# Attention states, biases and weight parts moved between stages, and five batches in the second attention

### What is the reference?

```python
x = x + attn_a(layernorm(x))   # linear attention with decay, 16 heads of 16, blocks of 64
x = x + ffn(layernorm(x))      # D = 256, HID = 1024
x = x + attn_b(layernorm(x))   # random-feature attention across heads, 16 q and 8 kv heads
x = x + ffn(layernorm(x))      # the same weights again
# attn_a, for each block of a head, S is the state carried between blocks:
scores = (q @ k.T) * intra_decay
o = scores @ v + (q * q_decay) @ S
S = blk_decay * S + (k * k_decay).T @ v
# ffn:
w = (q4 - 7.5) * repeat(scale, 64) + lora_a @ lora_b          # for up and for down
y = relu(x @ w_up + b_up) @ w_down + b_down
# attn_b, per position, with qp, kp = [sin(p), cos(p)] of the normalised, rotated q, k:
kv = einsum("bhsf,bhsd->bsfd", kp, v); o = einsum("bhsf,bsfd->bhsd", qp, kv)
```

### Which lines change?

- There are six score buffers in place of four, and the sums of the states use other banks, so that the products of the values do not wait for them. State 0 and state 2 are made by one GpSimd operation each from a flag table that ScalarE writes; the additions for states 1 and 3 are gone, and TensorE adds one product more for each of the four uses instead.
- VectorE multiplies score groups 8 to 11 before the first residual, and not around the first norm. TensorE does value groups 10 and 11, their states, the first scale of a down part and all four bias products around that norm. In the second feed-forward the bias products stand before the norm's transposes.
- Ten filler matmuls are taken out around the first attention and norm, and four of the nine before the last norm are replaced by the bias products.
- The low parts of the second attention's weights, and parts 4 to 7, have other places. The others' norm stands behind the fourth hidden group.
- The second attention's batches have 4, 4, 3, 3 and 2 heads of keys in place of four times 4, and its last two heads are multiplied at half width.

```diff
+PROBS = 6
...
         WARM_START, WARM_LAST = 2, 9
-        K_HALVES = [(0, HKV // 2), (HKV // 2, HKV)]
+        BATCHES = [(0, 0, 4), (0, 4, 8), (1, 0, 3), (1, 3, 6), (1, 6, 8)]
...
-            pool.wait_ge(s["state_aged"], 1)
-            pool.tensor_tensor(state[:, 1], state[:, 1], u_own, ALU.add).then_inc(s["states_made"], 1)
+            def first_state(sl, raw, flag):
+                pool.tensor_tensor(state[:, sl], raw, flagged[:, flag:flag + 1, :].broadcast_to([P, KT, P]), ALU.mult).then_inc(s["states_made"], 1)
+            pool.wait_ge(s["flagged"], 2)
+            pool.wait_ge(s["state_chain"], STATE_SUMS)
+            first_state(0, raw_oth[:], 1)
             pool.wait_ge(s["out_hi"], 1)
             pool.tensor_tensor(out_lo[:], out_f[:], low(out_hi[:]), ALU.subtract).then_inc(s["out_lo"], 1)
-            pool.wait_ge(s["state_aged"], 2)
-            pool.tensor_tensor(state[:, 2], state[:, 2], cst[:, C_BLOCK:C_BLOCK + P].unsqueeze(1).broadcast_to([P, KT, P]),
-                               ALU.mult).then_inc(s["states_made"], 1)
+            first_state(2, raw_own, 0)
...
-            pool.tensor_tensor(state[:, 3], state[:, 3], u_oth, ALU.add).then_inc(s["states_made"], 1)
             up_low(1)
             up_low(2)
+            wb_low(0)
+            wb_low(1)
             pool.wait_ge(s["xn1"], 2)
...
             up_low(3)
-            for i in range(3):
+            for i in range(4):
                 down_low(i)
-            pool.wait_ge(s["xn1o"], 1)
-            wb_low(0)
-            down_low(3)
-            wb_low(1)
             pool.wait_ge(s["x1_ready"], 3)
...
                 ins.then_inc(s["state_aged"], 1)
-            act.wait_ge(s["state_chain"], STATE_FIRST)
+            act.wait_ge(s["states_made"], 1)
             aged(1)
...
-                if i >= 4:
-                    dve.wait_ge(s["pv_done"], i - 3)
+                if i >= PROBS:
+                    dve.wait_ge(s["pv_done"], i - PROBS + 1)
                 times_decays(dve, i).then_inc(s["probs_ready"], 1)
...
             assert st.n == STATE_SUMS
-            st.wait(dve)
-            st.done(dve.scalar_tensor_tensor(out=state[:, 0], in0=raw_oth[:], scalar=cst[:, C_FIRST + 1:C_FIRST + 2], in1=blocks,
-                                             op0=ALU.mult, op1=ALU.mult))
-            assert st.n == STATE_FIRST
             for i in range(4, 8):
...
             attended_low(0)
+            for i in range(8, 11):
+                decayed(i)
             attended_low(1)
+            decayed(11)
             def statistics(name, src, t, n):
...
             dve.wait_ge(s["xb0"], 2)
-            decayed(8)
             for t in range(2):
...
                 statistics("x1_ready", x1[t], t, t + 1)
-            inverse_std(2, range(2), lambda: decayed(9))
+            inverse_std(2, range(2), lambda: part_scaled(3))
             normalise("1", x1, range(2))
-            decayed(10)
-            decayed(11)
+            part_whole(3)
             split_lo("1", KT, slice(0, OWN), features(O[0]))
-            part(3)
             dve.wait_ge(s["dn_in"], 16)
+            attended_low(2)
+            attended_low(3)
             part(4)
...
             part(5)
-            attended_low(2)
-            attended_low(3)
+            part(6)
             hidden_rest(dve, "0", 1)
-            part(6)
+            part(7)
+            hidden_rest(dve, "0", 2)
             residual(2)
+            hidden_rest(dve, "0", 3)
             statistics("x1_ready", x1[2], 2, 3)
-            def behind_third():
-                hidden_rest(dve, "0", 2)
-                part_scaled(7)
-            inverse_std(3, range(2, 3), behind_third)
+            inverse_std(3, range(2, 3))
             normalise("1o", x1, range(2, 3))
-            part_whole(7)
-            hidden_rest(dve, "0", 3)
             dve.wait_ge(s["table2_in"], 16)
...
+                t, k0, k1 = BATCHES[i]
+                dve.wait_ge(s["sq_sin"], i + 1)
                 dve.tensor_reduce(mix_of(t, k0, k1), difference_of(t, k0, k1), AX.X, ALU.add).then_inc(s["mix_sums"], 1)
...
+            for i in range(len(BATCHES)):
+                mixes(i)
+                mixes_turned(i)
             for n, r in enumerate(MIXED_ORDER):
...
                 pe.wait_ge(s["probs_ready"], i + n)
-                if i == 0:
-                    pe.wait_ge(s["state_chain"], STATE_SUMS)
                 for par in range(2):
...
             def from_states(sls, g):
-                pe.wait_ge(s["states_made"], 1 if sls[0] < 2 else 3)
+                first, u = sls[0], u_own if sls[0] < 2 else u_oth
+                pe.wait_ge(s["state_chain"], STATE_SUMS)
                 pe.wait_ge(s["q_dec"], 2)
-                for sl in sls:
-                    ins = pe.matmul(pv_out(sl, g), state[:, sl, g, :], q_dec[:, g, QSLICE[sl]], start=False, stop=sl == sls[-1])
+                pe.matmul(pv_out(first + 1, g), u[:, g, :], q_dec[:, g, QSLICE[first + 1]], start=False, stop=False)
+                pe.wait_ge(s["states_made"], 1 + first // 2)
+                pe.matmul(pv_out(first, g), state[:, first, g, :], q_dec[:, g, QSLICE[first]], start=False, stop=False)
+                pe.wait_ge(s["state_aged"], 1 + first // 2)
+                ins = pe.matmul(pv_out(first + 1, g), state[:, first + 1, g, :], q_dec[:, g, QSLICE[first + 1]], start=False, stop=True)
                 ins.then_inc(s["o_ready"], 1)
+            def up_biases(groups):
+                for i in groups:
+                    pe.matmul(U[i][:, :], bias_r[:, i * P:(i + 1) * P], ones_r, start=True, stop=False)
             scores(2)
             scores(3)
-            keep_busy(T[0], 2)
             values(0, 2)
...
             from_states((0, 1), 0)
+            for f in range(4, 8):
+                scores(f)
             values(6, 2)
             from_states((0, 1), 1)
-            for f in range(4, 8):
-                scores(f)
             pe.wait_ge(s["dequantised"], 3)
             pe.wait_ge(s["out_lo"], 1)
+            for kt in range(KT):
+                pe.wait_ge(s["o_hi"], kt + 1)
+                for t in range(2):
+                    out_by_high(A_OUT[t][:, 0:D], kt, t, out_hi, out_lo)
+            pe.wait_ge(s["o_lo"], 2)
             for t in range(2):
-                for kt in range(KT):
-                    pe.wait_ge(s["o_hi"], kt + 1)
-                    out_by_high(A_OUT[t][:, 0:D], kt, t, out_hi, out_lo)
-                if t == 0:
-                    pe.wait_ge(s["o_lo"], 2)
                 out_by_low(A_OUT[t][:, 0:D], t, out_hi).then_inc(s["attn_out"], 1)
-            keep_busy(O[0], 2)
+            values(8)
+            values(9)
+            from_states((2, 3), 0)
             pe.wait_ge(s["x1_ready"], 2)
             part(3)
-            values(8)
-            keep_busy(O[0], 4)
-            values(9)
-            from_states((2, 3), 0)
+            values(10)
+            values(11)
+            from_states((2, 3), 1)
+            part_scale(4)
+            pe.wait_ge(s["bias_r"], 1)
+            pe.wait_ge(s["probs_ready"], 12)
+            up_biases((0, 1))
             transposes("1", O[0], (0, 1), 0)
-            keep_busy(O[1], 2)
-            def up_biases(groups):
-                for i in groups:
-                    pe.matmul(U[i][:, :], bias_r[:, i * P:(i + 1) * P], ones_r, start=True, stop=False)
+            up_biases((2, 3))
             def up_first(k, n_hi):
-                up_biases((0, 1))
                 feat_by_high([up_out(n_hi, m) for m in range(2)], up_hi, up_lo, [0, P], slice(0, OWN), f"hi{k}", KT, first=False)
...
-            pe.wait_ge(s["probs_ready"], 12)
             up_first("1", "0")
+            part_product(4)
             up_first_low("1", "0")
-            part_scale(4)
             up_block("0", 2)
-            part_product(4)
+            part_scale(5)
             up_block("0", 3)
-            values(10)
-            values(11)
-            from_states((2, 3), 1)
-            part(5)
-            up_biases((2, 3))
+            part_product(5)
             pe.wait_ge(s["up_lo"], 4)
             up_block("0", 4)
-            up_block("0", 5)
-            part(6)
+            part_scale(6)
             pe.wait_ge(s["o_lo"], 4)
             tok(A_OUT[2][:, 0:D], oT_hi, oT_lo, tile(2), out_hi, out_lo, 0, D).then_inc(s["attn_out"], 1)
+            part_product(6)
+            up_block("0", 5)
+            part(7)
             up_block("0", 6)
-            part_scale(7)
             up_block("0", 7)
-            part_product(7)
-            pe.wait_ge(s["x1_ready"], 3)
             for m in range(6):
...
                 down("0", 0, m)
-            for m in range(4):
+            pe.wait_ge(s["x1_ready"], 3)
+            for m in range(2):
                 down("0", 1, m)
-            others_transposes()
             pe.wait_ge(s["dn_lo"], 4)
...
                 down("0", 0, m)
-            for m in range(4, HT):
+            others_transposes()
```

(113 more changed lines are left out.)

36 lines of the change are left out of this document (15 added, 21 removed).

### What did one profiled run look like?

The page is one execution under the profiler, slowest core; times in us unless marked ns, Lnnn a source line. Parts: engine busy times, 40 slices in busy tenths (PEclk is TensorE's granted clock), DMA queues, the critical chain, the costliest instruction groups (busy, mean ns, idle before and its releaser), DMA issues.

```text
span 99.0 us, 2204 instructions; the slowest of 8 cores (96.5 to 99.0 us)
## 1 busy us (share of the span) xinstructions
PE 89.4 (90%) x872; PEld 77.9 (79%) x872; DVE 68.7 (69%) x167; ACT 50.6 (51%) x121; POOL 40.9 (41%) x41
## 2 busy tenths in 40 slices
PE   0989797999989999999998799999999997999980
PEld 0436686868757968899997787999989995999980
DVE  0497249998889799886999784796999366354301
ACT  5037559999971521174955054457699415324000
POOL 7002491896959784155558704800492000000000
PEclk9999999999999999999999999999999999999998
DMA  1889999998000300000000011000000000000011
GB/s 17 256 210 293 304 295 184 246 374 335 35 0 6 110 0 0 7 0 0 0 0 0 7 26 27 0 0 0 10 0 0 7 0 0 0 0 7 0 53 53
DMA packets 3034, 7.08 MB, mean 71 GB/s; under 512 B 464, under 2 KB 1360, under 8 KB 2768
## 3 DMA queue, kind: packets, MB, share of 16 engines
q1 hardware_dynamic: 3024, 6.94, 23.9%
HBM read 6.54 MB, written 0.26 MB: 69 GB/s over the span
## 4 chain that ended last, share of the span: by engine, by line
PE 57%; DVE 11%; DMA 11%; ACT 10%; SPq 3%; issue 3%; POOL 3%; DVEq 0%
DMA attending<-lora 11%; PE quad L1491 4%; PE bank L1060 4%; PE bank L1062 4%; PE bank L1061 4%; ACT decay L536 4%; PE bank L1265 4%; PE bank L1076 4%; PE quad L1462 3%; PE bank L1274 2%; PE quad L1228 2%; ACT q_alone L560 2%; DVE dn_f L808 2%; PE quad L1060 2%; PE quad L1061 2%
## 5 line engine op out<-in xcount | busy, mean ns | idle before, releaser
L1060 PE MATMUL bank<-dn_hi,h_hi 128*128 128x256 f32 x40 | 11.5, 288 | 0.9 <-POOL dn_lo L461 0.9
L1062 PE MATMUL bank<-dn_lo,h_hi 128*128 128x256 f32 x40 | 11.2, 279 | 0.0
L1061 PE MATMUL bank<-dn_hi,h_lows 128*128 128x256 f32 x40 | 11.2, 279 | 0.0
L358 DVE SCALAR_TENSOR_TENSOR h_lows<-quad,h_hi 128x512 fp32r<-128x512 f32 x10 | 6.8, 684 | 4.1 <-ACT h_hi L617 4.1
L408 POOL TENSOR_TENSOR qkv_lo<-qkv_f,qkv_hi 128x256 fp32r<-128x256 f32 x6 | 5.2, 882 | 10.6 <-ACT qkv_hi L524 8.2
L617 ACT ACTIVATE h_hi<-quad 128x512 fp32r<-128x512 f32 x10 | 5.8, 596 | 7.2 <-PE quad L1062 3.6
L507 ACT ACTIVATE rs_t<-mv,eps 128x2 f32<-128x2 f32 (+1 forms) x7 | 2.1, 295 | 12.7 <-DVE mv L759 4.0
L1060 PEld LDWEIGHTS bank<-dn_hi,h_hi 128*128 128x128 f32 x40 | 7.5, 188 | 1.2 <-POOL dn_lo L461 1.1
L1076 PE MATMUL bank<-cst 128*128 128x128 f32 (+1 forms) x56 | 8.4, 284 | 0.0
L294 DVE TENSOR_TENSOR attending<-quad,decay 128x512 f32<-128x512 f32 x12 | 7.6, 683 | 0.7 <-PE quad L1228 0.4
L1076 PEld LDWEIGHTS bank<-cst 128*128 128x128 f32 x56 | 7.1, 191 | 0.6 <-issue 0.3
(11 more groups left out here) (217 smaller groups left out, 270.4 us busy)
## 6 DMA issues: line engine op xcount, KB each, us to landing
up_f<-up_q SPq DMA_DIRECT2D x1, 1024.0 KB, 13.0
dn_f<-dn_q SPq DMA_DIRECT2D x1, 1024.0 KB, 16.3
qkv_f<-wqkv SPq DMA_DIRECT2D x2, 384.0 KB, 6.8
attending<-lora SPq DMA_DIRECT2D x1, 768.0 KB, 10.6
xin<-x SPq DMA_DIRECT2D x2, 256.0 KB, 3.3
qkv_f<-wb SPq DMA_DIRECT2D x1, 512.0 KB, 7.3
row<-rows SPq DMA_DIRECT2D x1, 448.0 KB, 14.8
cst<-table SPq DMA_DIRECT2D x1, 320.0 KB, 7.4
```

The lines of the kernel that those rows point to most:

```text
L358: dve.scalar_tensor_tensor(out=dst, in0=ps, scalar=0.0, in1=low(h_hi[:, ms, cols_]), op0=ALU.max, op1=ALU.subtract).then_inc(s[f"h_lo{k}"], 1)
L1060: pe.matmul(ps, a_hi, b_hi, start=start, stop=False)
L1061: pe.matmul(ps, a_lo, b_hi, start=False, stop=False)
L1062: return pe.matmul(ps, a_hi, b_lo, start=False, stop=stop)
```

### What were the times without the change?

| | before |
|---|---|
| time, median of 3 runs | 101.0 us (100.3 to 102.3) |
| the profiled execution's own time | 101.02 us |
| its span on the slowest core (the 8 cores) | 99.0 us (96.5 to 99.0) |
| TensorE busy | 89.4 us, 90% |
| VectorE busy | 68.7 us, 69% |
| ScalarE busy | 50.6 us, 51% |
| GpSimd busy | 40.9 us, 41% |
| TensorE and VectorE busy, 30 to 35 us | 5.00 and 4.24 us |
| 35 to 40 us | 4.72 and 4.52 us |
| 40 to 50 us | 10.00 and 8.39 us |
| 50 to 55 us | 4.11 and 4.89 us |
| 80 to 85 us | 4.47 and 3.67 us |

### What did the forecast say?

TensorE's queue was taken to bound the kernel from first norm to second attention, with latency the limit around the norm. Gains of 3.3 us less 0.9 us charged gave 2.4 us, so 98.6 us, range 96.7 to 100.9 us.

### Did it help?

The kernel now needs 3.0% less time.

The changed kernel took 97.69 us (median of 4 runs, 97.39 to 99.17) beside 100.72 us for the kernel before (100.3 to 102.3): a ratio of 0.9703, with a 95% interval of 0.963 to 0.9776. It is faster by 3.0%. Runs over 1.5% above the fastest of the same kernel are left out of the ratios, here the 102.3 and the 99.17 us.

The account below looks back on a forecast made before the run.

Parts of the forecast that it names:

- Work moved into the norm's hole: Around the first norm: the last two value groups, their states and the first biases move there, 1.5 us off TensorE's chain.
- the first biases: First feed-forward's bias products, moved to the norm: 0.70 us, of which half was counted because they were partly hidden.
- the values' term: Last two value groups with their states, moved from the first feed-forward to the norm: 0.58 and 0.59 us.
- Taking fillers out gives nothing by itself.: Around the first norm: latency is the limit, so only real work moved there counts; no gain for removing fillers alone.
- The low weights out of GpSimd's way: Ahead of the last down part: 1.30 us of GpSimd moves to idle time; TensorE's wait there is 0.9 us.
- The last feed-forward's biases: Bias products in the middle of the last feed-forward go into the norm's hole: 0.45 us gained.
- The smaller last batch: Second attention: its smaller last batch ends 0.4 us sooner, an estimate from 4.35 us for sixteen products.
- the added products: Each use of the states takes one product more; the two uses left outside the norm's hole cost about 0.6 us.
- VectorE's earlier score groups: Groups 9, 10 and 11 multiplied before the first residual: up to 1.9 us ahead of the norm, 0.3 us net charged.
- The forecast's other side: Score multiplications delay the first residual by 1.9 us, VectorE stays the limit: about 0.8 us gain, 100.2 us; within 2%: 0.39.

### Why was the prediction right, and where it missed?

The main cause: real work of TensorE (the last two value groups and their states) was taken out of the first feed-forward and put in the place of fillers around the norm ahead of it. That stage had been latency with fillers in its gaps and nearly kept its length (37.6 us to its end before, 38.0 after); the feed-forward went from 17.9 to 15.3 us. Both halves of the swap are needed. With the value groups put back alone the kernel took 99.80 us, 0.3% under the kernel before; with the fillers put back alone 100.03 us, the same as the kernel before; with only the fillers taken out of the kernel before 101.10 us, 0.8% slower. The forecast was 98.6 us and faster, and 97.69 us was measured; a ratio of 0.9703 is 3.0 us of 100.72 (2.3 to 3.7 by its interval), and 2.4 us were forecast. The mechanism was forecast; that the total came so near is in part luck, since the charges were too high, one loss was missed and other terms were off both ways.

- **Work moved into the norm's hole, forecast 1.5 us for values, states and half of the first biases.** The mechanism was right; the size of the values' term was too small. With them back the feed-forward was 1.9 us longer and the way to it 0.5 us shorter, about 1.5 us net where 1.2 had been counted for them, and the ratio rose by 2.7 points. In the feed-forward they cost more than their 1.39 us because they stood ahead of the products that VectorE needs to dequantise the down parts: its next dequantisation came 1.83 us later, 0.41 us of it for VectorE's own copies that moved along. The rest of the 2.7 points, some 0.6 us, is a stall in the second attention that no step of the forecast has and whose cause is open. The biases of the first feed-forward, counted with 0.35 us, brought nothing: with them back the feed-forward was 0.3 us longer and began 0.45 us earlier.
- **"Taking fillers out gives nothing by itself."** Right for the kernel before, and the run that did only this was even slower. The prediction missed why they were worth having: without them the granted clock fell to half on three of eight cores in the profiled run, and in each of the others two or three cores had as low a mean clock (0.983). And once the hole was filled, the same ten cost 2.3 us, so taking them out was a condition of the gain.
- **The low weights out of GpSimd's way, forecast 0.9 us.** With the old order of these parts put back the feed-forward was 1.2 us longer and the ratio of the three quickest runs 0.9 points higher, so the size was about right for cores that keep their clock. But the median of all ten runs was 99.58 us, and in eight of them at least one core had a mean clock of 0.978 to 0.983, in the profiled one behind a wait of TensorE that is 1.8 us long in place of 0.7. That side of the term was not forecast. What the prediction didn't say either is that the term holds only with the value groups gone: the new order alone made the kernel before 1.2% slower, since the others' norm then waits for two more dequantised parts that TensorE's queue delivers late.
- **The last feed-forward's biases, forecast 0.45 us.** With the biases put back, the stretch behind the last norm's transposes was 0.3 us longer.
- **The smaller last batch, forecast 0.4 us.** The stretch from the first product to the first copy of a result went from 4.34 to 4.11 us on every core. TensorE ran its products there without a gap before, too, so batches that come sooner cannot have shortened it; the last two of sixteen head products at half width are worth 0.27 us (an estimate from 4.35 us for the sixteen), which is about what was won. No run tested it. On three cores of eight, the slowest among them, the stall ahead of the last products made the whole group 4.74 to 5.01 us long, against 4.35 before, and so more than took it back.
- **Charged: 0.6 us for the added products and 0.3 us for VectorE's earlier score groups.** Each added product took 0.2 us and not 0.3, and with all that was moved there the way to the end of the norm grew by only 0.35 us. So 0.9 was too much.
- **Not forecast: a loss of 0.45 us.** From the others' first up product to the first batch product the changed kernel takes 17.09 us, 16.64 before. The copy of the second norm's transposes starts 4.3 us after that first product, 3.85 before; the change puts the transposes of the others' hidden tokens (0.44 us) ahead of them. No run undid this alone, so that cause is read from the trace and not shown.

The forecast's other side, VectorE's 1.9 us of score groups delaying the first residual in full, did not come: the residual starts at 33.3 us, 32.8 before. The earlier scores and the operation for state 0 that left VectorE take most of it back, as the trace reads.

The parts do not add up one by one: undone singly, they cost 2.7, 3.0, 0.9 and 1.0 points of a gain of 3.0, so some of them pay only while others are there, as the swap of fillers and real work does.

### What carries over to other kernels?

A filler matmul can mark a place where real work costs little: look for work in the next stage that has its inputs by then, and take the fillers out in the same step, since either half alone brought nothing here. Look at the granted clock of every core when fillers go or waits grow, and at all the runs and not only the quickest. When an engine's queue also carries the products that another engine waits for in a chain, count what moving work off that queue does for the chain, and not only its length. An order of work on the other engines that pays in the final form can cost time when it is tried first, so a part that measures slower alone is not yet refuted.

### What did the runs show of the hardware that was not expected?

TensorE's clock fell though each gap was short. With the ten fillers taken out of the kernel before, TensorE was on one core busy 1.40 and 1.48 us in two stretches of 2 us, with waits of 0.60, 0.52 and 0.57 us, before its granted clock went from 1.00 to 0.50; it was back at 1.00 from 44 us on. Other cores with the same waits kept it. With the old order of part 7 put back, one core fell to 0.50 behind a wait of 1.76 us while the others did not. The Trainium skill, "TensorE: Matmul & The Clock Gate", Part 1, says that a hardware monitor switches the engine between 1.2 and 2.4 GHz by how busy it has been; the two levels are what these rows show.

The products of the second attention stalled ahead of their last matmuls on three cores of the changed kernel, for 0.2 to 0.5 us, with nothing waited for that the profile shows (0.20 us of "issue" on the slowest one). With the value groups back it was five cores and up to 0.75 us, with the biases back two cores and 0.55 us, with the old order of part 7 one core and 0.75 us, with the fillers in the changed kernel none, and none in the kernel before. The stall stands behind the 125th of the 128 matmuls, and behind the 126th with the biases back, where the trace has one instruction of TensorE fewer ahead of them (1211 and not 1212). That points to a place in TensorE's program and not to a wait for data. The Trainium skill, "Runtime: NRT & Kernel Launch", "Instruction fetch mechanics", says that each sequencer fetches its instructions in blocks by its own DMA queue while it runs. Whether such a fetch is this stall, no run here tells.
